# Routed rows of a mixture-of-experts layer: at most two row tiles gathered a unit, those of the last two batches among them

## The chip, the cores and the metric

The kernel runs on one core of one Trainium2 chip. The metric is the device time of one execution in microseconds (us). A core has five engines that work beside each other: TensorE (PE, matmuls; its weight loads are PEld), VectorE (DVE), ScalarE (ACT), GpSimd (POOL) and SyncE (SP, which here only issues transfers). Each takes its own instructions strictly in order and waits for the others by semaphores.

## The reference, cut to what matters

One transformer block on x of 16 batches of 512 tokens, 256 wide, all in float32:

```
xn  = layernorm(x)
attn = causal softmax attention of xn, 16 heads of 64, projected by Wo
gate values = top 2 of sigmoid(xn @ gate_w + gate_b) over 16 experts, divided by their sum
ffn = xn + shared_mlp(xn) + sum over the 2 chosen experts of value * expert_mlp(xn)
out = x + attn + ffn
```

An expert's MLP is silu(xn @ wg) * (xn @ wu) @ wd with 128 hidden columns. The kernel computes an expert only for the tokens that chose it. The change touches the last sum alone: the two expert rows of a token are fetched, multiplied by their gate values and added.

## The kernel before

The kernel works in units. A unit is one pair of heads of one batch: 16 batches x 8 pairs = 128 units (UNITS), and the program runs through steps u = -3 to 131 (STEPS). Every engine has its own loop over the same steps, so its instructions stand in step order, and within a step in the order that its loop writes. In a step u the engines do the following for attention.

- PE transposes the softmax weights of unit u (L686, groups t3, t1 and then t20), computes the scores of unit u + 1 (L697), the projections of unit u + 2 (L659, L672), a part of the output projection (L727) and at last the weighted sum of unit u (L711, "weigh"). In steps with u % 8 = 1 the shared MLP adds two groups (L743).
- DVE starts with split_out of unit u - 1 (L1002), which empties the PSUM bank of the weighted sum of unit u - 1, copies transposed weights, masks the scores and finds their maximum (L980), inverts the sums (L986) and splits projections.
- POOL multiplies the softmax weights of unit u + 1 by these inverses (normalise, L1306), first those of row blocks 3 and 1 (behind invert 31), then those of blocks 2 and 0 (behind invert 20). In steps with u % 8 = 6, 7, 0 or 1 it also prepares a quarter of the next batch's base (L1258, L1260) in between.

PSUM is a ring of eight banks handed out in program order; PE takes the next one and waits until its former holder was emptied. The first scores of step u come into the bank that held the weighted sum of unit u - 1, so they wait for split_out (L1002) on DVE.

The routed part runs beside attention. Tokens are scattered by expert into queued_rows, 79 tiles of slots are computed and stored as routed_rows (the last at step 89), and then the results are brought back: for each of 64 items (b, q), a tile of 128 tokens, POOL issues two indirect gathers of 128 x 256 floats (gather_rows, L1297, one for each chosen expert) at the very end of its step. DVE adds both, times their weights, at the very end of the next step (add_routed, L1183, two instructions an item, all first ones and then all second ones), directly ahead of its split_out. Four items have buffers (rows, two tiles of two items each), and item m may be gathered when item m - 4 was added.

For batches 0 to 13 the attention result was stored as partial_rows; it is loaded again as acc (load_acc, L574), the routed rows are added to acc, and store_out (L579) writes the output. The last two batches (LATE = 14) add the routed rows straight to base before the output projection does (add_out, L1016, waits for that), and store_attended (L564) writes it out at the end of the batch.

Which item is gathered in which step is the list ITEMS. For a late batch quarter q is due at step b * 8 - 2 + q: steps 110 to 113 for batch 14 and 118 to 121 for batch 15. The other 56 items wait in a queue in order and leave it from step 91 on. The steps of load_acc and store_out follow from ITEMS (a batch is stored two steps after the gather of its last item).

Of the kernel before, what the change touches and what calls it, by code (L numbers as in the profile page):

```python
# [30 lines left out]
B, T, D = 16, 512, 256  # L31
# [3 lines left out]
QT = T // P  # L35
NTOK = B * T
TT = NTOK // P
PAIRS = H // 2
# [264 lines left out]
def stream(nc, ins, dram, keep, out):  # L303

    with ExitStack() as ctx:
# [115 lines left out]
        LATE = B - 2  # L421
        ITEMS, waiting = [], [(b, q) for b in range(LATE) for q in range(QT)]
        for u in range(LAST_TICK + 2, UNITS + 4):
            for b in range(LATE, B):
                if 0 <= u - (b * PAIRS - 2) < QT:
                    ITEMS.append((u, b, u - (b * PAIRS - 2)))
            for _ in range(2):
                if waiting and u >= waiting[0][0] * PAIRS + 12:
                    ITEMS.append((u, *waiting.pop(0)))
        ITEM = {(b, q): m for m, (_, b, q) in enumerate(ITEMS)}  # L430
# [917 lines left out]
def program(nc, ins, out):  # L1348
    with ExitStack() as ctx:
        def sb(name, shape, dt=F32):  # L1350
            return ctx.enter_context(nc.sbuf_tensor(name, shape, dt))

        dram = {
            "xn": nc.dram_tensor("xn_rows", [B, P, QT, D], F32).ap(),
            "partial": nc.dram_tensor("partial_rows", [B, P, QT, D], F32).ap(),
            "experts": nc.dram_tensor("expert_rows", [E, P, HALVES * WROW], F32).ap(),
            "queued": nc.dram_tensor("queued_rows", [SLOTS, D], F32).ap(),
            "routed": nc.dram_tensor("routed_rows", [SLOTS, D], F32).ap(),
        }
        keep = {  # L1360
            "ident_r": sb("ident_r", [P, P], F32R),
            "mask": sb("mask", [P, T]),
            "wqk": sb("wqk_all", [P, PAIRS, 2, HALVES, KD, P], F32R),
            "wv": sb("wv_all", [P, HALVES, KD, H * DK], F32R),
            "wo": sb("wo_all", [P, HALVES, PAIRS, D], F32R),
            "shared": sb("shared_all", [P, HALVES, WROW], F32R),
            "weight": [sb(f"weight{n}", [P, TT]) for n in range(2)],
            "slot": [sb(f"slot{n}", [P, TT], I32) for n in range(2)],
            "weight_row": sb("weight_row", [P, SLOT_TILES], I32),
        }  # L1370
        keep["gates"] = nc.alloc_sbuf_tensor_at("gates", [P, TT, E], F32, offset=FLEX_AT)
        stage_a(nc, ins, dram, keep)
        stream(nc, ins, dram, keep, out)
# [21 lines left out]
```

How the kernel before makes its waits and increments, by code:

```python
            @block.sync  # L140
# [1 line left out]
                def load_x(b):  # L142
                    if b >= DEEP:
                        sp.wait_ge(xn_done, b - DEEP + 1)
                    sp.dma_start(x_in[b % DEEP][:, :, :], x_src[b]).then_inc(x_loaded[b % DEEP], DMA)
# [1 line left out]
                def store(b):  # L147
                    sp.wait_ge(xn_done, b + 1)
                    sp.dma_start(dram["xn"][b], xn[b % DEEP][:, :, :]).then_inc(xn_stored[b % DEEP], DMA)
# [12 lines left out]
                    if b + DEEP < B:  # L162
                        load_x(b + DEEP)
                    if b == len(loads):
                        for n, name in enumerate(("wg", "wu", "wd")):
                            src = ins["L0_ffn_shared_" + name]
                            to = shared_in[:, n * WPART:(n + 1) * WPART]
                            if n < 2:
                                to, src = to.rearrange("p (k f) -> p k f", k=KD), src.rearrange("(k p) f -> p k f", p=P)
                            sp.dma_start(to, src).then_inc(stage_loaded[len(loads)], DMA)
                for r in range(DEEP):
                    sp.wait_ge(xn_stored[r], B // DEEP * DMA)
# [1 line left out]
            @block.gpsimd  # L174
# [2 lines left out]
                pool.memset(eps[:, :], EPS).then_inc(made, 1)  # L177
                pool.memset(keep["mask"][:, :], 0.0).then_inc(made, 1)
                pool.wait_ge(made, 3)
                pool.affine_select(out=ident[:, :], in_=ident[:, :], compare_op=ALU.not_equal, fill=1.0, base=0,
```

## Time and profile before

| | us |
|---|---|
| median of three runs | 1945.4 |
| lowest and highest of them | 1942.23, 1946.08 |
| the profiled execution | 1945.6 |
| its span, first to last instruction | 1943.9 |
| PE busy in it | 1885.9 (97%) |
| DVE, ACT, POOL busy | 1402.0, 1222.1, 1021.0 |

The span is the trace's own time axis; 1.7 us of the execution lie outside of it. A busy share is the share of the span in which the engine worked on something. The granted clock is the clock that TensorE got, 1.00 for the full 2.4 GHz and 0.50 for 1.2 GHz; in a stretch it is the mean over that stretch.

### The profile page before, as it was taken

To read this page: it belongs to the slowest core of one execution; us is meant where nothing else is said; L and a number is where in the kernel's file an instruction comes from. 1 tells how busy PE (TensorE), PEld (TensorE's weight loads), DVE (VectorE), ACT (ScalarE), POOL (GpSimd) and SP (SyncE) were. 2 spreads that over 40 slices of the span, in tenths; PEclk is the share of its full clock that TensorE was granted. 3 is DMA by queue.
4 is the path that set the end of the run, shared out by engine and by line. 5 is a ranking of instruction groups with operands and counts; after the bars stand their busy time and mean duration, and the time that the engine had idled before them with its cause. 6 is when DMAs were issued, how large, how long until landed. Compare 5 with 4: busy or idle time off the path is not lost.

```text
span 1943.9 us, 53517 instructions
## 1 busy us (share of the span) xinstructions
PE 1885.9 (97%) x20558; PEld 1744.8 (90%) x20558; DVE 1402.0 (72%) x4086; ACT 1222.1 (63%) x3340; POOL 1021.0 (53%) x1512
## 2 busy tenths in 40 slices
PE   6889999999999999999999999999999999999998
PEld 5878899999999998999999999999999999988897
DVE  7658886767677766767666667667667888888875
ACT  4356566766666665666666666666666666656564
POOL 2233437777777744343343344343435868687752
PEclk9999999999999999999999999999999999999999
DMA  9525422434343413545544455445422232424200
GB/s 256 188 105 180 155 92 85 137 113 144 115 145 113 135 43 124 170 143 180 170 152 156 166 164 173 146 155 191 155 78 76 86 121 88 121 88 126 72 23 12
DMA packets 158604, 249.92 MB, mean 129 GB/s; under 512 B 27281, under 2 KB 112529, under 8 KB 158353
## 3 DMA queue, kind: packets, MB, share of 16 engines
q1 hardware_dynamic: 134688, 150.79, 23.8%
q0 software_dynamic: 23664, 95.70, 15.2%
q8 instruction: 167, 2.74, 0.6%
q14 instruction: 85, 0.69, 0.1%
HBM read 151.54 MB, written 94.90 MB: 127 GB/s over the span
## 4 chain that ended last, share of the span: by engine, by line
PE 85%; POOL 4%; DVE 2%; issue 2%; ACT 1%; DMA 0%; POOLq 0%; SPq 0%; DVEq 0%
PE d_bank L659 18%; PE d_bank L711 14%; PE d_bank L697 12%; PE d_bank L686 10%; PE d_bank L727 9%; PE d_bank L672 8%; PE d_bank L785 6%; PE d_bank L772 3%; POOL d_probs L1306 3%; PE d_bank L743 2%; POOL d_rows L1297 1%; PE d_bank L795 1%; DVE d_probs L980 1%; PE d_bank L732 1%; PE d_bank L754 1%
## 5 line engine op out<-in xcount | busy, mean ns | idle before, releaser
L1306 POOL TENSOR_SCALAR d_probs<-d_probs,d_inverse 128x512 f32<-128x512 f32 (+3 forms) x1024 | 556.1, 558 | 738.8 <-DVE d_inverse L986 738.5
L854 ACT ACTIVATE d_probs<-d_probs,d_bias 128x512 f32<-128x512 f32 (+3 forms) x1024 | 562.6, 552 | 158.6 <-DVE d_bias L980 158.6
L980 DVE CUSTOM_DVE_ANT_0 d_probs<-d_bank,mask 128x512 f32<-128x512 f32 (+3 forms) x1024 | 430.3, 485 | 4.5 <-PE d_bank L697 4.0
L659 PE MATMUL d_bank<-d_xnt,wqk_all 128*128 128x512 f32 x1536 | 411.8, 404 | 1.5 <-DVE d_xnt L1033 1.5
L659 PEld LDWEIGHTS d_bank<-d_xnt,wqk_all 128*128 128x128 f32 x1536 | 273.4, 190 | 54.0 <-DVE d_xnt L1033 1.7
L711 PE MATMUL d_bank<-d_probs_t,d_v 128*64 128x128 f32 x5120 | 308.0, 275 | 0.0
L711 PEld LDWEIGHTS d_bank<-d_probs_t,d_v 128*64 128x64 f32 x5120 | 277.1, 137 | 17.1 <-issue 5.4
L697 PE MATMUL d_bank<-d_ks,d_qs 64*128 64x512 f32 (+3 forms) x3072 | 283.4, 331 | 8.3 <-issue 6.9
L697 PEld LDWEIGHTS d_bank<-d_ks,d_qs 64*128 64x128 f32 x3072 | 251.7, 192 | 24.4 <-issue 7.7
L686 PEld LDWEIGHTS d_bank<-ident_r,d_probs_moved 64*128 64x128 f32 x5120 | 223.5, 135 | 37.6 <-issue 37.3
L686 PE MATMUL d_bank<-ident_r,d_probs_moved 64*128 64x64 f32 x5120 | 239.1, 245 | 14.0 <-POOL d_probs L1306 13.5
L991 DVE TENSOR_TENSOR d_qs<-d_bank,d_qs 128x512 fp32r<-128x512 f32 x128 | 88.5, 692 | 201.2 <-ACT d_qs L860 201.2
L872 ACT ACTIVATE d_out_t<-d_bank 128x512 fp32r<-128x512 f32 x128 | 76.4, 597 | 242.9 <-PE d_bank L711 242.9
L847 ACT ACTIVATE d_probs_t<-d_bank 128x512 f32<-128x512 f32 (+1 forms) x384 | 188.2, 525 | 54.4 <-PE d_bank L686 40.6
L727 PEld LDWEIGHTS d_bank<-wo_all,d_out_t 128*128 128x128 f32 x1536 | 200.9, 190 | 12.2 <-issue 1.7
L973 DVE COPY d_probs_t<-d_bank 128x512 f32<-128x512 f32 (+1 forms) x384 | 206.5, 592 | 5.6 <-PE d_bank L686 5.3
L672 PEld LDWEIGHTS d_bank<-wv_all,d_xnt 128*128 128x128 f32 x1536 | 198.4, 189 | 11.0
L727 PE MATMUL d_bank<-wo_all,d_out_t 128*128 128x256 f32 x1536 | 206.5, 281 | 1.5 <-DVE d_out_t L1002 1.5
L672 PE MATMUL d_bank<-wv_all,d_xnt 128*128 128x256 f32 x1536 | 200.3, 280 | 0.0
L854 ACT ACTIVATION_READ_ACCUMULATOR d_probs<-d_probs,d_bias 128x1 f32 x1024 | 193.7, 189 | 0.0
L1002 DVE TENSOR_TENSOR d_out_t<-d_bank,d_out_t 128x512 fp32r<-128x512 f32 x128 | 88.3, 690 | 109.3 <-ACT d_out_t L872 108.7
L1297 POOL DMA_INDIRECT d_rows<-routed_rows,slot x128 | 132.0, 1031 | 34.6 <-issue 34.6
(122 smaller groups left out, 2291.7 us busy)
## 6 DMA issues: line engine op xcount, KB each, us to landing
queued_rows<-d_zeros SPq DMA_DIRECT2D x79, 256.0 KB, 2.4
d_x<-queued_rows SPq DMA_DIRECT2D x79, 256.0 KB, 3.3
routed_rows<-d_y SPq DMA_DIRECT2D x79, 256.0 KB, 2.3
expert_rows<-d_w SPq DMA_DIRECT2D x32, 384.0 KB, 3.1
a_x_in<-in_L_attn_x SPq DMA_DIRECT2D x16, 512.0 KB, 7.0
xn_rows<-a_xn SPq DMA_DIRECT2D x16, 512.0 KB, 4.8
d_normal<-xn_rows SPq DMA_DIRECT2D x32, 256.0 KB, 3.6
d_base<-in_L_attn_x SPq DMA_DIRECT2D x32, 256.0 KB, 3.0
```

The costliest lines, as they stand in the source:

```text
L659: last = pe.matmul(to[:, :], wqk[:, n % PAIRS, "qk".index(kind), wa, k, :], xnt[n // PAIRS % 2][:, xb, k, :], start=first, stop=(k == KD - ...
L672: last = pe.matmul(to[:, t * 2 * P:(t + 1) * 2 * P], xnt[b % 2][:, xa, k, tok * P:(tok + 1) * P], wv[:, wb, k, cols], start=(k == 0 and (x ...
L686: last = pe.transpose(to[r][:, off:off + DK].bitcast(F32R), moved[half(r), i, h, j * P:(j + 1) * P], ident[half(r), half(r)])
L697: last = pe.matmul(to[h][:, at * P:at * P + cols], qs[r][qa][half(h), i * P:(i + 1) * P], ks[r][kb][half(h), 0:cols], start=(n == 0), stop ...
L711: last = pe.matmul(to[half(h), i * P:(i + 1) * P], v[u // 2 % 2][:, j, col:col + DK], probs_t[fill][:, h, at + j, :], start=(j == 0), stop ...
L727: last = pe.matmul(to[:, s * D:(s + 1) * D], out_t[g % 2][oa][:, j, cols], wo[:, wb, g % 4 * GROUP + j, :], start=(j == 0 and n == 0), sto ...
L847: act.activation(probs_t[fill][:, :, :, half(0)], bank(f"t{fill}", u)[:, 0:2 * slots * DK].rearrange("p (h j n) -> p h j n", h=2, n=DK), A ...
L854: act.activation(part, part, ACT.Exp, bias=bias[:, i, h:h + 1], scale=-1.0, accum_out=total[which][:, at % 4:at % 4 + 1]).then_inc(exp_don ...
L973: dve.tensor_copy(probs_t[fill][:, :, :, half(1)], bank(f"t{fill}", u, 1)[:, 0:2 * slots * DK].rearrange("p (h j n) -> p h j n", h=2, n=DK ...
L980: dve.tensor_tensor_reduce(out=probs[:, i, h, 0:cols], in0=bank(f"s{fill}", u, h)[:, at * P:at * P + cols], in1=mask[:, T - cols:T], scale ...
L1297: pool.indirect_dma_start(out=rows[m % 4 // 2][:, m % 2 * 2 + n, :], out_offset=None, in_=dram["routed"][:, :], in_offset=bass.IndirectOff ...
L1306: pool.tensor_scalar(part, part, inverse[which][:, at % 4:at % 4 + 1], 1.0, ALU.mult, ALU.mult).then_inc(norm_done, 1)
```

## The change

Before, a step took the due quarter of a late batch and two items of the queue beside it, so three items in steps 110 to 113 and in step 118; the queue was then empty, and steps 119 to 121 had one item each. After, a due quarter counts as one of the two, so a step has at most two items.

```diff
         for u in range(LAST_TICK + 2, UNITS + 4):
-            for b in range(LATE, B):
-                if 0 <= u - (b * PAIRS - 2) < QT:
-                    ITEMS.append((u, b, u - (b * PAIRS - 2)))
-            for _ in range(2):
+            due = [(b, u - (b * PAIRS - 2)) for b in range(LATE, B) if 0 <= u - (b * PAIRS - 2) < QT]
+            ITEMS += [(u, *item) for item in due]
+            for _ in range(2 - len(due)):
                 if waiting and u >= waiting[0][0] * PAIRS + 12:
                     ITEMS.append((u, *waiting.pop(0)))
```

By this list the items (b, q) of each step are:

| steps | before | after |
|---|---|---|
| 91 to 109 | two a step, (0,0) to (9,1) | the same |
| 110, 111 | (14,0) (9,2) (9,3); (14,1) (10,0) (10,1) | (14,0) (9,2); (14,1) (9,3) |
| 112, 113 | (14,2) (10,2) (10,3); (14,3) (11,0) (11,1) | (14,2) (10,0); (14,3) (10,1) |
| 114 to 117 | (11,2) to (13,1), two a step | (10,2) to (12,1), two a step |
| 118 | (15,0) (13,2) (13,3) | (15,0) (12,2) |
| 119, 120, 121 | (15,1); (15,2); (15,3) | (15,1) (12,3); (15,2) (13,0); (15,3) (13,1) |
| 122 | none | (13,2) (13,3) |

The number of gathers (128) and of adds (128) stays. Batches 9 to 13 are stored one to four steps later, batch 13 at step 124 where it was at 120. No instruction of PE or ACT changes or moves. The changed file is one line shorter, so that what was L1297 is L1296 in it.

POOL, end of step 110 and first half of step 111, before. d_rows0 and d_rows1 are the two gather buffers, slot0 and slot1 the token's places with its two experts, inverse31 and inverse20 the inverses for the two halves of normalise.

```order
L1306 TENSOR_SCALAR d_probs<-d_probs,d_inverse20 128x128 x2
L1297 DMA d_rows1_994<-routed_rows,slot0 128x256
L1297 DMA d_rows1_994<-routed_rows,slot1 128x256
L1297 DMA d_rows1_994<-routed_rows,slot0 128x256
L1297 DMA d_rows1_994<-routed_rows,slot1 128x256
L1297 DMA d_rows0_993<-routed_rows,slot0 128x256
L1297 DMA d_rows0_993<-routed_rows,slot1 128x256
L1306 TENSOR_SCALAR d_probs<-d_probs,d_inverse31 128x512 x2
```

The same place after:

```order
L1305 TENSOR_SCALAR d_probs<-d_probs,d_inverse20 128x128 x2
L1296 DMA d_rows1_994<-routed_rows,slot0 128x256
L1296 DMA d_rows1_994<-routed_rows,slot1 128x256
L1296 DMA d_rows1_994<-routed_rows,slot0 128x256
L1296 DMA d_rows1_994<-routed_rows,slot1 128x256
L1305 TENSOR_SCALAR d_probs<-d_probs,d_inverse31 128x512 x2
```

Two gathers have left the place ahead of the next normalise; the same holds for steps 111, 112, 113 and 118.

DVE, end of step 111 (the adds of step 110's items) and the start of step 112, before; the names in brackets are the semaphores that an instruction waits for.

```order
L1183 SCALAR_TENSOR_TENSOR d_base0<-d_rows1_994,weight0,d_base0 128x256 [waits d_base_made,d_gathered2]
L1183 SCALAR_TENSOR_TENSOR d_acc1_1005<-d_rows1_994,weight0,d_acc1_1005 128x256 [waits d_acc_loaded1,d_gathered3]
L1183 SCALAR_TENSOR_TENSOR d_acc1_1005<-d_rows0_993,weight0,d_acc1_1005 128x256 [waits d_acc_loaded1,d_gathered0]
L1183 SCALAR_TENSOR_TENSOR d_base0<-d_rows1_994,weight1,d_base0 128x256 [waits d_first_added]
L1183 SCALAR_TENSOR_TENSOR d_acc1_1005<-d_rows1_994,weight1,d_acc1_1005 128x256 [waits d_first_added]
L1183 SCALAR_TENSOR_TENSOR d_acc1_1005<-d_rows0_993,weight1,d_acc1_1005 128x256 [waits d_first_added]
L1002 TENSOR_TENSOR d_out_t11<-d_bank4,d_out_t10 128x512 [waits d_w_hi]
```

The same place after:

```order
L1182 SCALAR_TENSOR_TENSOR d_base0<-d_rows1_994,weight0,d_base0 128x256 [waits d_base_made,d_gathered2]
L1182 SCALAR_TENSOR_TENSOR d_acc1_1005<-d_rows1_994,weight0,d_acc1_1005 128x256 [waits d_acc_loaded1,d_gathered3]
L1182 SCALAR_TENSOR_TENSOR d_base0<-d_rows1_994,weight1,d_base0 128x256 [waits d_first_added]
L1182 SCALAR_TENSOR_TENSOR d_acc1_1005<-d_rows1_994,weight1,d_acc1_1005 128x256 [waits d_first_added]
L1001 TENSOR_TENSOR d_out_t11<-d_bank4,d_out_t10 128x512 [waits d_w_hi]
```

Two adds have left the place ahead of split_out (L1002). In steps 120, 121 and 122 it is the other way round: there two adds came ahead of it where one item's stood, and in step 123 four where none stood.

## Rows read from the trace of the kernel before

**Rows 1.** The page: busy us and share of TensorE
```profile
PE 1885.9 (97%) x20558; PEld 1744.8 (90%) x20558; DVE 1402.0 (72%) x4086; ACT 1222.1 (63%) x3340; POOL 1021.0 (53%) x1512
```

**Rows 2.** Busy time by stretch (start:end length, busy us; PEclk, DMA, GB/s): units 104 to 107
```profile
1629.55:1641.49 11.94, 11.94 (x142) 10.94 (x140) 9.41 (x30) 7.99 (x23) 9.85 (x14) 1.00 0.44 135
1641.49:1656.46 14.97, 14.87 (x155) 13.15 (x153) 11.88 (x33) 8.85 (x24) 11.96 (x19) 1.00 0.13 37
1656.46:1668.73 12.27, 11.96 (x143) 10.94 (x142) 9.74 (x31) 7.99 (x23) 6.64 (x9) 1.00 0.49 155
1668.73:1681.56 12.83, 12.74 (x150) 11.72 (x148) 11.38 (x33) 8.60 (x24) 9.64 (x16) 1.00 0.48 140
```

**Rows 3.** The same view, columns PE, PEld, DVE, ACT, POOL: units 112 to 115
```profile
1730.54:1746.16 15.62, 13.45 (x142) 12.28 (x141) 12.12 (x32) 8.09 (x23) 13.82 (x19) 0.89 0.39 119
1746.16:1762.02 15.86, 14.88 (x155) 13.13 (x153) 12.76 (x35) 8.84 (x24) 13.90 (x20) 1.00 0.17 51
1762.02:1776.58 14.56, 13.46 (x144) 12.29 (x142) 11.22 (x34) 8.10 (x23) 10.19 (x14) 0.88 0.62 194
1776.58:1789.52 12.94, 12.58 (x152) 11.63 (x150) 11.48 (x34) 8.59 (x24) 8.96 (x14) 1.00 0.30 89
```

**Rows 4.** The same view: units 120 to 122
```profile
1838.39:1855.06 16.67, 14.48 (x142) 13.17 (x141) 11.88 (x32) 8.09 (x23) 10.95 (x17) 0.80 0.16 49
1855.06:1869.59 14.53, 14.53 (x154) 12.89 (x153) 10.56 (x30) 8.84 (x24) 9.11 (x15) 1.00 0.07 20
1869.59:1881.37 11.78, 11.78 (x142) 10.78 (x140) 9.18 (x29) 7.99 (x23) 4.75 (x8) 1.00 0.22 69
```

**Rows 5.** Timeline of TensorE (start, us, instructions, idle before and releaser), unit 112
```profile
1733.88 0.83 PE L686 MATMUL d_bank<-ident_r,d_probs_moved 64*128 64x64 f32 x16 [2.17 <-POOL d_probs L1306]
1734.52 3.42 PE L697 MATMUL d_bank<-d_ks,d_qs 64*128 64x512 f32 x24
1737.87 1.91 PE L659 MATMUL d_bank<-d_xnt,wqk_all 128*128 128x512 f32 x6
```

**Rows 6.** Timeline of TensorE, units 114 and 120
```profile
1764.95 3.11 PE L697 MATMUL d_bank<-d_ks,d_qs 64*128 64x512 f32 x24 [1.10 <-issue]
...
1841.75 1.20 PE L686 MATMUL d_bank<-ident_r,d_probs_moved 64*128 64x64 f32 x16 [2.19 <-POOL d_probs L1306]
1842.74 3.81 PE L697 MATMUL d_bank<-d_ks,d_qs 64*128 64x512 f32 x24
```

**Rows 7.** Timeline of TensorE, units 104 and 106
```profile
1631.38 2.13 PE L697 MATMUL d_bank<-d_ks,d_qs 64*128 64x512 f32 x24
1633.44 1.65 PE L659 MATMUL d_bank<-d_xnt,wqk_all 128*128 128x512 f32 x6
...
1658.60 2.13 PE L697 MATMUL d_bank<-d_ks,d_qs 64*128 64x512 f32 x24 [0.31 <-issue]
```

**Rows 8.** Costliest groups: the gathers on GpSimd (busy us, mean ns of one, idle before)
```profile
L1297 POOL DMA_INDIRECT d_rows<-routed_rows,slot x128 | 132.0, 1031 | 34.6 <-issue 34.6
```

**Rows 9.** Timeline of GpSimd, steps 103 (first row) and 111
```profile
1624.32 2.27 POOL L1306 TENSOR_SCALAR d_probs<-d_probs,d_inverse 128x512 f32<-128x512 f32 x4 [0.72 <-DVE d_inverse L986]
...
1727.22 2.27 POOL L1306 TENSOR_SCALAR d_probs<-d_probs,d_inverse 128x512 f32<-128x512 f32 x4
...
1731.24 2.49 POOL L1306 TENSOR_SCALAR d_probs<-d_probs,d_inverse 128x384 f32<-128x384 f32 x4
```

**Rows 10.** Timeline of VectorE, first instruction of steps 114 and 122
```profile
1764.16 0.69 DVE L1002 TENSOR_TENSOR d_out_t<-d_bank,d_out_t 128x512 fp32r<-128x512 f32 x1
...
1870.34 0.69 DVE L1002 TENSOR_TENSOR d_out_t<-d_bank,d_out_t 128x512 fp32r<-128x512 f32 x1
```

**Rows 11.** Busy time by stretch: two us inside unit 120
```profile
1840.00:1842.00 2.00, 0.25 (x5) 0.28 (x5) 2.00 (x5) 0.14 (x1) 1.84 (x4) 0.71 0.01 4
```

**Rows 12.** Transfers: loads of acc (median us to landing); the timeline's last stores of acc
```profile
d_acc<-partial_rows SPq DMA_DIRECT2D x28, 256.0 KB, 2.9
1815.51 27.84 SPq L579 DMA_DIRECT2D out<-d_acc  x4
```

## The prediction

> **What bounds the kernel now.** The page comes first: TensorE is busy for 1885.9 of 1943.9 us [rows 1], so that 58 us of waits are all that a change of order alone can win, besides matmuls that run slower than they could. PE's own instructions don't change here, so only those two matter. Next I cut the stretch from step 104 to step 122 into units, each from PE's first transpose (L686) to that of the next unit. A step is found by its marks: GpSimd's first routed gathers must be step 91's, they end as PE starts unit 92, and every eighth unit has the two groups of L743. The programme of PE repeats every eight units, so unit 104 is the twin of 112 and of 120, 105 that of 113 and 121, 106 that of 114 and 122, 107 that of 115. The reader is to compare the lengths of twins. Units 104 to 107, with two items a step, last 11.94, 14.97, 12.27 and 12.83 us at full clock, PE idle for 0, 0.10, 0.31 and 0.09 of them [rows 2]. Units 112 to 115, behind the three-item steps 110 to 113, last 15.62, 15.86, 14.56 and 12.94 [rows 3]; PE is idle for 2.17, 0.98, 1.10 and 0.36, and two of them have a mean clock of 0.89 and 0.88. Unit 120, behind three-item step 118, lasts 16.67 with 2.19 idle and a clock of 0.80 [rows 4]. Units 110, 111 and 116 to 119 have their twins' lengths within 0.1 us and are not shown.
>
> The timelines then say why. A gather holds GpSimd for 1.03 us and has 0.27 us of issue before it (34.6 over 128) [rows 8], so 1.30. In a step with two items and a prepared base GpSimd still waits 0.72 us for DVE's inverse before it normalises [rows 9]: it has room to spare, but under one gather. With a third item it has 2.6 us more to do and falls behind; in step 111 normalise starts at 1727.22 with no wait, 3.3 us before PE starts unit 112, where in step 103 it starts 5.2 us before unit 104 (1624.32 against 1629.55) [rows 2, 9], the second half runs from 1731.24 to 1733.73 [rows 9], and PE's t20 transposes of unit 112, which need it, start at 1733.88 after 2.17 us [rows 5]. DVE is the second path: split_out stands behind the adds, and the first scores behind split_out. At unit 114 it starts at 1764.16 and ends at 1764.85 [rows 10], and PE's scores start at 1764.95 after 1.10 us of idleness [rows 6]; in its twin 106, with four adds in place of six, this wait is 0.31 [rows 7].
>
> Each of the three waits above 1 us is followed by a stretch at 1.2 GHz. The 24 score matmuls (L697) take 3.42, 3.11 and 3.81 us there [rows 5, 6] and 2.13 at full clock [rows 7]; the six of L659 take 1.91 and 1.65 [rows 5, 7]. For unit 112 this adds up: 2.17 + 1.29 + 0.26 = 3.72, against 15.62 - 11.94 = 3.68 between the twins.
>
> **The change part by part.** *Steps 110 to 113.* Each loses two gathers on GpSimd (2.6 us) and two adds on DVE, and then has just what steps 102 to 105 have: two items, a quarter of a base. It enters from two-item steps, as they do. So units 112 to 115 should get the lengths of 104 to 107: 58.98 - 52.01 = 6.97 us less. That two of a step's adds go to base and not to acc changes neither their shape nor their number, and base was made earlier in the same step on GpSimd, ahead of the gathers.
>
> *Step 118.* It loses two gathers and two adds. Unit 120 should get its twin's 11.94: 16.67 - 11.94 = 4.73 less.
>
> *Steps 119 to 122.* They get 2, 2, 2 and 4 gathers more, and DVE's steps 120 to 123 as many adds. Here something is given back. Units 121 and 122 last 14.53 and 11.78 now [rows 4], with two adds ahead of split_out, and 14.97 and 12.27 in their twins with four [rows 2]: 0.44 + 0.49 = 0.93 us more. Split_out of step 122 starts 0.75 us after the unit's start now (1870.34 - 1869.59) [rows 10, 4]; in step 114, behind six adds, it was 2.14. Unit 123 has no turn of a next batch and 11.78 us as unit 122; behind its four adds but without the shared MLP's work it is like unit 104, which has no wait, so I take nothing for it. Its upper bound is the 0.49 of unit 122. GpSimd has no base to prepare in step 122, so its four gathers fit as they do in step 106.
>
> *SP.* Stores and loads of acc for batches 9 to 13 move by one to four steps. A load of acc lands after 2.9 us [rows 12] and is issued two steps (over 23 us) ahead of the first add that needs it, nearly as before. In step 114, where load_acc(12) stood between the pieces of the next batch's normal rows, nothing of acc is left in the queue. The last store of acc is issued by 1843.35 now [rows 12] and by about 1885 after; the span ends near 1933, when base of batch 15 is stored, so that is hidden by some 45 us. The four row buffers never bind: with two items a step, item m - 4 belongs to step u - 2 and was added at the end of step u - 1.
>
> Sum: 6.97 + 4.73 - 0.93 = 10.77 us. The profiled execution took 1945.6, so 1934.8; it lies 0.2 above the median of 1945.4, which I leave aside.
>
> The clock can be priced in another way. In the whole stretches the lost clock is (1 - 0.89) x 15.62 = 1.72, (1 - 0.88) x 14.56 = 1.75 and (1 - 0.80) x 16.67 = 3.33 us, 6.80 in all. PE's idle time there is 6.80 as well (2.17 + 0.98 + 1.10 + 0.36 + 2.19), of which the twins keep 0.50. The Trainium skill, "TensorE: Matmul & The Clock Gate", section "HAM oscillation — how this bites in real kernels", prices throttled time at one half of its length and adds it to the waits; by that the gain would be 6.80 + 6.30 - 0.93 = 12.2 us and the time 1933.4. The rows speak for less: in 1840 to 1842 the clock is already at 0.71 while PE works for only 0.25 us [rows 11], and idle time at half clock costs nothing. I keep the twins' difference, which holds both effects, and take 1933.4 as a bound.
>
> **The rivals.**
> *The slow clock does not hang on these waits* (0.05). If the chip lowered TensorE's clock at such times anyway, only the waits would go: 6.30 - 0.93 = 5.4, so 1940.2. For it speaks that a wait of 1.10 us is short for such a cost. Against it: all three slow stretches of these nineteen units begin right at one of the three longest waits, and the 0.98 us of unit 113, which are in pieces, bring none [rows 3]. The same section of the Trainium skill's page ties a fall of the clock to long waits for data, so by it these short ones would not be the cause and the time would be 1940.2; the trace does not bear it out.
>
> *A wait is left at the new place* (0.07). DVE's step 121 has the shared MLP's splits and now four adds. Should its split_out come as late as in step 114, PE would wait 1.10 and lose clock, and unit 122 would be as long as 114 and not as 106: 14.56 - 12.27 = 2.29 more, so 1937.1. Against it: the twin shows 0.31 with the same work [rows 7].
>
> *GpSimd has no room in four two-item steps of which it prepares base* (0.03). If the 0.72 us were used up, by gathers or normalises that take longer next to DVE's adds, waits like unit 120's (4.73) would come back, one at each of the two places: 1934.8 + 9.5 = 1944.3, no measurable change. Against it: steps 102 to 105 hold the same work, and the wait for DVE is there at 0.72 and not shrinking to zero.
>
> *Slower* (0.03). Items of late batches and of acc now share steps 119 to 121, where each step had a late one alone. DVE takes adds in order, so an acc load that comes late would hold the late item's second add, split_out behind it and PE's scores behind that. This decides only when a load takes more than the two steps, over 23 us against 2.9 [rows 12]; then each of four units would lose as much as unit 120 did, 18.9 us, and the time would be 1953.7. SP would have to be blocked for that long.
>
> That the change doesn't do what it says is excluded by the two engines' order shown above.
>
> **How the numbers follow.** The forecast of 1934.8 has a chance of 0.82. Its own range: 1933.4 from the clock's other price, and less if the phase of later waits falls well; the three runs before span 3.85 us, half of it each way gives 1932.9 to 1936.7. To leave no more than 2 in 10 out, the range takes in the left-over wait at 1937.1 with a little of its spread, and as much below: 1931.8 to 1938.3. A measurement of this kernel tells about 0.2%, 3.9 us, from no change: faster is below 1941.5, and holds the forecast, the left-over wait and the clock rival, 0.94. Within it lies GpSimd's rival, 0.03; slower has 0.03.
>
> **What would show it.** In the changed kernel's timeline of TensorE, no wait for POOL's d_probs in units 112, 113 and 120; units 112 to 115 within 0.3 us of 11.94, 14.97, 12.27, 12.83; unit 120 at 11.94, 121 and 122 at 14.97 and 12.27 with a wait of about 0.3 before L697; clock 1.00 throughout. On GpSimd, a wait of about 0.7 us for DVE's inverse in steps 111 to 113 and 119 to 121. The prediction is wrong if a clock below 1.00 stands in a unit without a wait, if a new wait above 1 us appears in units 121 to 124, or if units before 110, which nothing here touches, change by more than 1 us.

## The result

| kernel | executions | median us | mean us | lowest, highest | ratio to before, 95% interval |
|---|---|---|---|---|---|
| before, beside the first result | 7 | 1944.71 | 1943.8 | 1940.06, 1946.08 | |
| before, beside the experiments | 54 | 1944.27 | 1944.5 | 1940.35, 1951.70 | |
| changed, beside the first result | 7 | 1936.5 | 1936.7 | 1934.76, 1938.48 | 0.9961 [0.9951, 0.9971] |
| changed, a second and a third time | 6, 6 | 1937.65, 1937.07 | 1936.7, 1936.9 | 1931.82, 1939.11 | 0.9963 [0.9950, 0.9976], 0.9960 [0.9943, 0.9977] |

The change makes the kernel faster by 0.4%: 1944.5 - 1936.7 = 7.8 us in the means of the 54 and of all 19 executions, give or take about 1 us by their scatter, where 10.8 was forecast. The first profiled execution of the changed kernel took 1934.76 us with a span of 1933.0, against 1945.6 and 1943.9, so this one pair of profiles differs by the forecast 10.8 us; the means do not.

The busy times of TensorE by stretch (columns as in [rows 2]) show where they went. First units 112 to 115 of the changed kernel, then 120 to 123:

```profile
1730.06:1741.95 11.89, 11.89 (x142) 10.96 (x140) 9.36 (x30) 7.99 (x23) 9.83 (x14) 1.00 0.17 46
1741.95:1756.90 14.95, 14.86 (x154) 13.14 (x152) 11.85 (x33) 8.85 (x24) 11.94 (x19) 1.00 0.34 106
1756.90:1769.23 12.33, 12.03 (x143) 10.98 (x142) 9.80 (x32) 7.98 (x23) 6.69 (x9) 1.00 0.43 130
1769.23:1782.15 12.92, 12.58 (x151) 11.64 (x150) 11.33 (x32) 8.59 (x24) 10.24 (x16) 1.00 0.31 84
1831.05:1842.99 11.94, 11.94 (x144) 10.94 (x142) 9.41 (x30) 7.99 (x23) 9.86 (x14) 1.00 0.17 46
1842.99:1857.96 14.97, 14.87 (x154) 13.15 (x152) 11.86 (x33) 8.85 (x24) 11.96 (x19) 1.00 0.25 72
1857.96:1870.23 12.27, 11.97 (x142) 10.95 (x140) 9.74 (x31) 7.99 (x23) 6.64 (x9) 1.00 0.28 87
1870.23:1882.43 12.20, 12.12 (x144) 11.04 (x142) 10.75 (x32) 7.51 (x22) 9.17 (x14) 1.00 0.15 45
```

The second number of a row is the unit's length. Units 112 to 115 last 52.09 us where they lasted 58.98 [rows 3], with a full clock throughout; unit 120 lasts 11.94 where it lasted 16.67 [rows 4]. Units 121 and 122 last 14.97 and 12.27, a little more than before, as their twins do [rows 2]. Unit 123 lasts 12.20; before it lasted 11.78. The second and third profiles of the changed kernel have the same lengths within 0.2 us: 52.11 and 51.94 for units 112 to 115, 11.98 and 11.88 for unit 120, 12.36 and 12.36 for unit 123.

On GpSimd the wait for DVE's inverse is back in step 111, at its step-103 length of 0.7 us [rows 9]:

```profile
1723.07 1.00 POOL L1296 DMA_INDIRECT d_rows<-routed_rows,slot  x1 [0.30 <-issue]
1724.77 2.27 POOL L1305 TENSOR_SCALAR d_probs<-d_probs,d_inverse 128x512 f32<-128x512 f32 x4 [0.70 <-DVE d_inverse L985]
```

What is left in TensorE's timeline is short. Units 114 and 122 have the wait ahead of the scores that the twin 106 has too [rows 7]:

```profile
1759.04 2.11 PE L696 MATMUL d_bank<-d_ks,d_qs 64*128 64x512 f32 x24 [0.30 <-issue]
...
1860.10 2.14 PE L696 MATMUL d_bank<-d_ks,d_qs 64*128 64x512 f32 x24 [0.30 <-issue]
```

Unit 115 has one of 0.34 us for GpSimd's d_probs, and in the second and third profiles unit 123 has such a wait too, here in the second:

```profile
1873.11 0.83 PE L685 MATMUL d_bank<-ident_r,d_probs_moved 64*128 64x64 f32 x16 [0.40 <-POOL d_probs L1305]
```

### The profile page after: what moved, and what is told of

Read it like the earlier page. It is cut to its first block, busy times and chain, and to the rows that moved or that the text cites. A ratio compares the mean times of both kernels' runs of the same rounds, so it can differ in the third digit from the quotient of the medians.

```text
span 1933.0 us, 53516 instructions
## 1 busy us (share of the span) xinstructions
PE 1879.6 (97%) x20558; PEld 1739.2 (90%) x20558; DVE 1399.1 (72%) x4086; ACT 1221.4 (63%) x3340; POOL 1021.4 (53%) x1512
## 4 chain that ended last, share of the span: by engine, by line
PE 88%; DVE 3%; POOL 2%; issue 1%; ACT 1%; DMA 0%; POOLq 0%; SPq 0%; DVEq 0%
PE d_bank L658 18%; PE d_bank L710 14%; PE d_bank L696 13%; PE d_bank L685 11%; PE d_bank L726 9%; PE d_bank L671 9%; PE d_bank L784 6%; PE d_bank L771 3%; PE d_bank L742 2%; POOL d_probs L1305 2%; PE d_bank L794 1%; DVE d_probs L979 1%; PE d_bank L731 1%; DVE d_probs_t L972 1%; PE d_bank L753 1%
## 5 line engine op out<-in xcount | busy, mean ns | idle before, releaser
L710 PE MATMUL d_bank<-d_probs_t,d_v 128*64 128x128 f32 x5120 | 307.8, 275 | 0.0
L710 PEld LDWEIGHTS d_bank<-d_probs_t,d_v 128*64 128x64 f32 x5120 | 276.9, 137 | 17.0 <-issue 5.2
L696 PE MATMUL d_bank<-d_ks,d_qs 64*128 64x512 f32 (+3 forms) x3072 | 278.9, 328 | 7.1 <-issue 5.7
L696 PEld LDWEIGHTS d_bank<-d_ks,d_qs 64*128 64x128 f32 x3072 | 247.8, 189 | 22.7 <-issue 6.4
L685 PE MATMUL d_bank<-ident_r,d_probs_moved 64*128 64x64 f32 x5120 | 239.4, 245 | 11.3 <-POOL d_probs L1305 10.3
L726 PEld LDWEIGHTS d_bank<-wo_all,d_out_t 128*128 128x128 f32 x1536 | 200.9, 190 | 12.2 <-issue 1.7
L671 PEld LDWEIGHTS d_bank<-wv_all,d_xnt 128*128 128x128 f32 x1536 | 198.1, 189 | 10.8
L1296 POOL DMA_INDIRECT d_rows<-routed_rows,slot x128 | 132.0, 1031 | 34.3 <-issue 34.3
```

Of the source, the lines that this page charges most:

```text
L671: last = pe.matmul(to[:, t * 2 * P:(t + 1) * 2 * P], xnt[b % 2][:, xa, k, tok * P:(tok + 1) * P], wv[:, wb, k, cols], start=(k == 0 and (x ...
L685: last = pe.transpose(to[r][:, off:off + DK].bitcast(F32R), moved[half(r), i, h, j * P:(j + 1) * P], ident[half(r), half(r)])
L696: last = pe.matmul(to[h][:, at * P:at * P + cols], qs[r][qa][half(h), i * P:(i + 1) * P], ks[r][kb][half(h), 0:cols], start=(n == 0), stop ...
L710: last = pe.matmul(to[half(h), i * P:(i + 1) * P], v[u // 2 % 2][:, j, col:col + DK], probs_t[fill][:, h, at + j, :], start=(j == 0), stop ...
L726: last = pe.matmul(to[:, s * D:(s + 1) * D], out_t[g % 2][oa][:, j, cols], wo[:, wb, g % 4 * GROUP + j, :], start=(j == 0 and n == 0), sto ...
L1296: pool.indirect_dma_start(out=rows[m % 4 // 2][:, m % 2 * 2 + n, :], out_offset=None, in_=dram["routed"][:, :], in_offset=bass.IndirectOff ...
```

## The experiments

### One place alone

The due items of batch 15 count, those of batch 14 don't, so steps 110 to 113 keep three items.

```diff
-            for _ in range(2 - len(due)):
+            for _ in range(2 - sum(b == B - 1 for b, _ in due)):
```

> Only batch 15's due items count as one of the two, so steps 110 to 113 keep three items and steps 118 to 121 have two, two, one and one. Theory (each place costs by itself): unit 120 shrinks from 16.7 to 11.9 us, units 112 to 115 stay at 15.6, 15.9, 14.6 and 12.9, units 121 and 122 stay at 14.5 and 11.8; so 4.7 us less than before in the profile, about 1941. Rival (the clock falls on its own there): only the wait of 2.2 us goes, a stretch below full clock stays in unit 120 or 121, about 1943.4.

Measured: median 1941.35 of 11 executions, ratio 0.9982 [0.9973, 0.9991]; mean 1940.9, 3.6 us below that of before. Units 112 and 120 of its profile:

```profile
1726.65:1742.35 15.70, 13.47 (x143) 12.31 (x142) 12.11 (x32) 8.10 (x23) 13.90 (x19) 0.89 0.40 118
1834.69:1846.67 11.98, 11.98 (x143) 10.99 (x142) 9.45 (x30) 7.99 (x23) 9.92 (x14) 1.00 0.17 46
```

Unit 112 is as long as before and unit 120 is mended, clock and all. So the place in unit 120 costs by itself, and its slow clock went with its wait, which is against the rival that it falls by itself. Unit 121 was expected to stay at 14.5 us and lasts 14.96: by this list step 119 has two items, so that four adds stand ahead of its split_out as in the twin.

### GpSimd's gathers alone

The changed kernel with two more gathers in each of the five steps. The gathers are extra work into a buffer that is free by then, and nobody reads them.

```diff
+        FULL = [110, 111, 112, 113, 118]
...
+                    if u in FULL:
+                        if FULL.index(u):
+                            pool.wait_ge(extra, FULL.index(u) * 2 * DMA)
+                        for n in range(2):
+                            pool.indirect_dma_start(
+                                out=y[:, n, :], out_offset=None, in_=dram["routed"][:, :],
```

> The changed kernel with two more gathers on GpSimd at the end of steps 110 to 113 and 118, into a buffer that nobody reads; DVE's adds stay at four. So GpSimd has the load of before and DVE that of after. Theory A (GpSimd's gathers alone make units 112, 113 and 120 long): PE waits about 2 us for POOL's d_probs in units 112 and 120 and loses clock behind it, units 112 and 120 at 15 to 16.5 us, while unit 114, whose wait came from DVE's adds, stays near 12.3; the time is about 8 us above the changed kernel's. Theory B (both are needed, since DVE's adds next to normalise are what slowed it): waits below 1 us and less than 3 us in all.

Measured: median 1941.41 of 12, ratio 0.9985 [0.9976, 0.9994]; mean 1941.2, 4.5 us above the changed kernel's 1936.7, where 8 were expected. TensorE's waits in units 112, 113, 114, 115 and 120, and then the windows of units 112 and 120:

```profile
1734.13 0.84 PE L686 MATMUL d_bank<-ident_r,d_probs_moved 64*128 64x64 f32 x16 [1.86 <-POOL d_probs L1306]
1748.17 0.84 PE L686 MATMUL d_bank<-ident_r,d_probs_moved 64*128 64x64 f32 x16 [0.49 <-POOL d_probs L1306]
1764.03 2.13 PE L697 MATMUL d_bank<-d_ks,d_qs 64*128 64x512 f32 x24 [0.49 <-issue]
1775.73 0.83 PE L686 MATMUL d_bank<-ident_r,d_probs_moved 64*128 64x64 f32 x16 [0.40 <-POOL d_probs L1306]
1839.14 0.84 PE L686 MATMUL d_bank<-ident_r,d_probs_moved 64*128 64x64 f32 x16 [1.86 <-POOL d_probs L1306]
```

```profile
1731.09:1746.51 15.42, 13.56 (x143) 12.40 (x142) 11.10 (x31) 8.10 (x23) 13.63 (x19) 0.89 0.18 53
1836.11:1851.45 15.34, 13.48 (x142) 12.28 (x140) 11.00 (x31) 8.09 (x23) 12.63 (x19) 0.89 0.12 36
```

In the profile theory A holds: the two gathers alone bring units 112 and 120 back to 15.4 and 15.3 us, with 1.86 us of wait of the 2.17 and 2.19 of before, and unit 114 stays near its twin. From the start of unit 91 to that of unit 127 this profile is 7.1 us longer than the mean of the changed kernel's three (455.97 against 448.92), near the 8 expected. It is the second slowest of the 12 executions (1944.45 us), so the price of 8 holds for it and not for the mean.

### DVE's adds alone

The kernel before, with both gathers of the late item left out in the same five steps. These items are added from rows that an earlier item left in the buffer, so that part of the output is other data; the adds are all there.

```diff
+        LEFT = [m for m, (u, b, q) in enumerate(ITEMS) if b == LATE or (b, q) == (B - 1, 0)]
...
-                    for n in range(2):
+                    for n in () if m in LEFT else (0, 1):
```

> The kernel before, with the two gathers of the late item left out in steps 110 to 113 and 118, so these items are added from stale rows; GpSimd has the load of after, DVE the six adds of before. Theory A: no wait for POOL's d_probs in units 112 and 120, but the first scores wait for split_out behind six adds: 1.1 to 1.2 us in each of units 112, 114 and 120, with 1.2 to 1.6 us of lost clock behind those that the clock follows; units 112, 114 and 120 each 1.2 to 2.7 us over their twins, the time 4 to 7 us above the changed kernel's. Theory B (DVE's adds matter in unit 114 alone): only unit 114 is long, by 2.3 us.

Measured: median 1940.2 of 12, ratio 0.9975 [0.9966, 0.9985]; mean 1939.4, 2.7 us above the changed kernel's, where 4 to 7 were expected. Its waits in units 112, 113, 114, 115 and 120:

```profile
1734.09 3.06 PE L699 MATMUL d_bank<-d_ks,d_qs 64*128 64x512 f32 x24 [0.70 <-issue]
1747.93 2.12 PE L699 MATMUL d_bank<-d_ks,d_qs 64*128 64x512 f32 x24 [0.34 <-issue]
1763.82 2.13 PE L699 MATMUL d_bank<-d_ks,d_qs 64*128 64x512 f32 x24 [1.09 <-issue]
1776.83 2.13 PE L699 MATMUL d_bank<-d_ks,d_qs 64*128 64x512 f32 x24 [0.79 <-issue]
1839.21 2.14 PE L699 MATMUL d_bank<-d_ks,d_qs 64*128 64x512 f32 x24 [0.79 <-issue]
```

No wait for POOL's d_probs is left in these units, and the scores wait in all three places: 0.70 and 0.79 us in units 112 and 120, less than the 1.1 to 1.2 expected, and 1.09 in unit 114, which is the 1.10 of before [rows 6]. So unit 114's wait was DVE's, and the waits in units 112 and 120 were GpSimd's with DVE close behind. Only unit 112 (14.21 us) is as far above its twin as theory A had it; units 114 and 120 last 13.05 and 12.87.

The single loads cost 4.5 and 2.7 us in the means against the changed kernel, but the two figures don't stand on the same list. This run has the list of before, whose units 121 to 123 are together 1.5 us shorter than the changed kernel's. With these 1.5 us added, an estimate, DVE's load cost 4.2 us, GpSimd's 4.5, and both together, which is the kernel before, 7.8 + 1.5 = 9.3.

The rows hold something on the clock as well. Behind 0.70 us the scores take 3.06 us, so the clock was slow (0.50 to 0.51 from 1735 to 1738 us); behind 1.09 us they take 2.13, the full-clock length [rows 7]. In before, the same 1.10 us had 3.11 behind it [rows 6].

### The kernel before, profiled twice more

Nothing is edited.

> The kernel before, profiled once more. Theory (the first profile was one with much lost clock at the three places, and that is why the forecast gain was too large): the waits in units 112, 113, 114, 120 come back at the same lengths within 0.1 us, while the stretches at 1.2 GHz behind them do not all come back; units 112, 114 and 120 together are 1 to 5 us shorter than 46.85. Rival (places and clock are fixed): the same lengths within 0.5 us.

> The same again, a third profile of the kernel before: the waits at the same places and lengths, the lost clock behind them different from one profile to the next.

Both took one execution: 1944.95 and 1945.83 us. Units 112, 114 and 120 of the first:

```profile
1730.69:1746.35 15.66, 13.52 (x144) 12.46 (x142) 12.11 (x32) 8.09 (x23) 13.86 (x19) 0.89 0.37 119
1762.26:1776.89 14.63, 13.54 (x142) 12.41 (x140) 11.49 (x34) 8.09 (x23) 10.28 (x14) 0.88 0.62 193
1838.78:1854.38 15.60, 13.50 (x143) 12.24 (x142) 11.53 (x32) 8.09 (x23) 10.87 (x17) 0.89 0.18 52
```

The waits are the same within 0.1 us. The three units sum to 45.89 us, and to 45.90 in the third profile, against the 46.85 of the first: 0.95 less, all of it in unit 120, whose mean clock was 0.80 in the first profile and is 0.89 in the two others. That is just under the 1 to 5 us that I expected, and twice the 0.5 of the rival, so neither was right. In these three profiles the slow stretches behind the waits are there each time.

### The changed kernel again

> The changed kernel once more, beside the kernel before, to see how far each kernel's own executions scatter and whether the granted clock goes with it. Theory: the scatter comes from waits early in the program that are there in both kernels and that are followed by a stretch at 1.2 GHz in some executions and not in others. Then length and mean clock go together: each 0.001 less of the mean clock costs about 1.9 us (0.001 x 1935), and the difference of the two kernels at equal clock is smaller than 10.8 us by what the clock itself gave. Expected medians 1936.5 and 1944.7. Rival: the scatter has another source; then executions of one kernel with equal clock differ by 2 us or more.

> The changed kernel once more, on the same chip and beside the same runs of before, for a better mean and a third profile. Theory: units 91 to 126 as in its first two profiles within 0.5 us, and what differs lies before unit 91 and behind unit 127, where short waits are followed by 3.4 or 6.8 us at 1.2 GHz; median 1936 to 1938, mean about 7.8 us below the mean of before. Rival: the changed steps themselves differ between executions by 1 us or more.

The medians came within 1.2 us of what was expected (table above). The theory of the third profile held: from the start of unit 91 to that of unit 127 the changed kernel takes 448.79, 449.00 and 448.97 us in its three profiles, and the kernel before 458.94, 458.03 and 458.19. Over 19 executions of the changed kernel and 54 of the kernel before, the mean granted clocks are 0.9927 and 0.9906. At equal clock the difference is smaller: at 0.992, 11 executions of the changed kernel have a mean of 1937.9 and 9 of before 1943.0, 5.1 us apart. But the rival came true as well: at one listed clock, which has only three digits, executions of before lie 4.4 us apart (22 at 0.990, from 1942.99 to 1947.36) and 7.0 us (16 at 0.991, from 1940.35 to 1947.32), where a step of 0.001 is worth 1.9. The mean clock alone doesn't account for the time.

The profiles show where executions of one kernel part. Unit 49 is one such place; the first row is the first profile of before, the second its second profile:

```profile
737.34:759.62 22.28, 19.27 (x174) 17.37 (x173) 12.86 (x34) 10.66 (x28) 9.47 (x16) 0.85 0.38 125
736.97:761.11 24.14, 20.68 (x175) 18.75 (x174) 12.86 (x34) 10.66 (x28) 9.46 (x16) 0.79 0.35 114
```

Over all eleven profiles of this study unit 49 takes 21.08 to 24.42 us and unit 67 takes 17.54 to 21.07, and no edit touches either. Another such place is PE's last stretch, from the first transpose of unit 127 to the end of the span. It takes 17.6 us in the first profile of the changed kernel, 19.1 in the second and 19.2 in the third; in the three profiles of before it takes 17.8, 17.8 and 17.9. That stretch in the second profile of the changed kernel:

```profile
1919.57 1.20 PE L685 MATMUL d_bank<-ident_r,d_probs_moved 64*128 64x64 f32 x16 [1.31 <-POOL d_probs L1305]
1920.70 2.93 PE L726 MATMUL d_bank<-wo_all,d_out_t 128*128 128x256 f32 x12
1923.56 3.60 PE L710 MATMUL d_bank<-d_probs_t,d_v 128*64 128x128 f32 x40
```

and in its first:

```profile
1918.10 1.16 PE L685 MATMUL d_bank<-ident_r,d_probs_moved 64*128 64x64 f32 x16 [1.31 <-POOL d_probs L1305]
1919.19 2.75 PE L726 MATMUL d_bank<-wo_all,d_out_t 128*128 128x256 f32 x12
1921.87 2.40 PE L710 MATMUL d_bank<-d_probs_t,d_v 128*64 128x128 f32 x40
```

The wait of 1.31 us ahead of it is the same; the 40 matmuls of L710 take 3.60 us in one and 2.40 in the other. That the changed kernel reaches its end some 10 us earlier is not the reason. With GpSimd's gathers alone the program reaches unit 127 at 1923.56 us, and the stretch is a long one (19.1 us):

```profile
1930.27 3.72 PE L711 MATMUL d_bank<-d_probs_t,d_v 128*64 128x128 f32 x40
```

The spread kernel below gets there at 1909.60, the earliest of all, and has a short one (17.7). With DVE's adds alone it is long (19.0), and in the two other experiments short. What decides it is not known.

### A better place for DVE's adds

The changed kernel, with the first item's two adds moved from ahead of split_out to ahead of the q split in the middle of the step, where DVE waits for ScalarE. Nothing else moves.

```diff
+                    done = [m for m, item in enumerate(ITEMS) if item[0] == u - 1]
+                    for m in done[:1]:
+                        add_routed(m, 0)
+                        add_routed(m, 1)
                     if there("q", u):
                         split_projected("q", u)
...
                     for part in range(2):
-                        for m in done:
+                        for m in done[1:]:
                             add_routed(m, part)
```

> The changed kernel with one edit on DVE: the first item's two adds stand ahead of the q split in the middle of the step, where DVE waits 1.2 to 2.2 us for ScalarE anyway, and only the second item's two adds stay ahead of split_out. Theory (adds right ahead of split_out cost PE): units with u % 8 = 1, 2 and 3 from 97 on lose 0.44, 0.5 and about 0.1 to 0.4 us each, unit 123 goes from 12.2 back to 11.8; about 1.2 us for each of four rounds of eight, so 3 to 5 us below the changed kernel, 1932 to 1934. Rival (GpSimd is the tighter one, and a gather that lands late now holds the q split and with it invert 20, normalise and the next transposes): waits for POOL's d_probs appear in units 112, 113, 120 and 121 and the time is the changed kernel's or above.

Measured: median 1929.08 of 5 (1925.77 to 1930.54), ratio 0.9920 [0.9906, 0.9934]. Its mean of 1929.0 is 7.7 us below the changed kernel's 1936.7, more than the 3 to 5 expected. The two kernels ran on different chips; the mean of before was 1944.8 us beside this run and 1944.5 and 1944.4 beside the changed kernel's, so the chips don't make the difference. Units 112, 113, 114 and then 120, 121, 122:

```profile
1727.49:1739.29 11.80, 11.80 (x142) 10.85 (x140) 9.84 (x29) 7.99 (x23) 10.24 (x15) 1.00 0.16 47
1739.29:1753.87 14.58, 14.58 (x154) 13.04 (x153) 11.91 (x33) 8.85 (x24) 11.83 (x18) 1.00 0.34 109
1753.87:1765.65 11.78, 11.78 (x142) 10.79 (x140) 10.53 (x31) 7.99 (x23) 7.29 (x11) 1.00 0.41 136
1826.70:1838.51 11.81, 11.81 (x143) 10.86 (x142) 9.84 (x29) 7.99 (x23) 10.25 (x15) 1.00 0.16 46
1838.51:1853.07 14.56, 14.56 (x154) 13.01 (x153) 11.90 (x33) 8.84 (x24) 11.80 (x18) 1.00 0.26 74
1853.07:1864.85 11.78, 11.78 (x142) 10.78 (x140) 10.53 (x31) 7.99 (x23) 7.29 (x11) 1.00 0.29 90
```

TensorE is busy for the whole of each unit; the 0.30 us wait of units 114 and 122 is gone, and with it what slowed units 112, 113, 120 and 121. In its profile no wait of PE above 0.2 us is left from unit 92 to unit 126. From the start of unit 95 to the start of unit 124 the spread kernel takes 359.37 us and the changed kernel 366.63: 7.3 us less, about 2.0 for a round of eight units, where I had counted 1.2. This is the fastest kernel of the study.

### The list of before with the adds so placed

> The list of before (three items in steps 110 to 113 and 118) with the edit on DVE of the spread kernel, so that each three-item step has the first item's adds in its middle and four adds, not six, ahead of split_out. Theory (both engines' paths count, GpSimd's cannot be mended on DVE): units 95 to 111 as short as in the spread kernel, but the waits for POOL's d_probs in units 112 and 120 stay at 1.5 to 2.2 us with slow clock behind them, unit 114 near 11.8; the time is 6 to 9 us above the spread kernel's 1929, 1935 to 1938. Rival (once DVE is relieved, GpSimd's third item fits): no wait above 0.5 us in 112 and 120, and the time is within 2 us of 1929.

Measured: median 1942.01 of 11, ratio 0.9978 [0.9967, 0.9990]; mean 1940.7, which is 11.7 us above the spread kernel's 1929.0 and 3.7 below that of before, where the time was expected 6 to 9 above the spread kernel's. Its waits in units 112, 113 and 114, and in unit 120:

```profile
1731.32 0.84 PE L686 MATMUL d_bank<-ident_r,d_probs_moved 64*128 64x64 f32 x16 [2.32 <-POOL d_probs L1309]
1745.65 0.83 PE L686 MATMUL d_bank<-ident_r,d_probs_moved 64*128 64x64 f32 x16 [0.81 <-POOL d_probs L1309]
1762.31 3.39 PE L697 MATMUL d_bank<-d_ks,d_qs 64*128 64x512 f32 x24 [1.28 <-issue]
...
1838.49 1.21 PE L686 MATMUL d_bank<-ident_r,d_probs_moved 64*128 64x64 f32 x16 [2.33 <-POOL d_probs L1309]
```

The waits for GpSimd stand, even longer than in before. Unit 114 was expected to be mended and is not. Its step 113 on DVE shows why the adds did not help there:

```profile
1754.06 2.71 DVE L1183 SCALAR_TENSOR_TENSOR d_base<-d_rows,weight,d_base 128x256 f32<-128x256 f32 x2
1756.69 0.68 DVE L991 TENSOR_TENSOR d_qs<-d_bank,d_qs 128x512 fp32r<-128x512 f32 x1
```

The two early adds take 2.71 us, at a moment when GpSimd, being late, normalises (from 1753.32 us on for 2.27); the q split and all that follows starts behind them. With the adds so placed, the list of items is worth 11.7 us in the means and not 7.8, and 13.1 in the profiles from unit 91 to unit 127, against 9.5. The profiles say why: units 112 to 115 and 120 are as long with three items as before (75.49 us against 75.02), but with two items they are 1.6 us shorter than in the changed kernel, and the 1.5 us that the change gave back in units 121 to 123 are not given back here.

## Why the prediction was right, and what was mis-sized

**What bounds the kernel.** Right. In five steps GpSimd had 2.6 us more to do than in a two-item step, where it has about 0.7 to spare, and DVE had two adds more; the two experiments with one load each show both paths, GpSimd in units 112 and 120 and DVE in unit 114, as read from the timelines.

**Units 112 to 115 and 120.** Right. The twins gave 6.97 and 4.73 us, the first pair of profiles 6.89 and 4.73. In the means of three profiles each they are 6.99 and 4.05, since unit 120 was about 1 us longer in the profile that the forecast was read from (16.67) than in the two later ones (15.60 and 15.67).

**What is given back.** Units 121 and 122 take 0.44 and 0.49 us more, exactly as their twins said. Unit 123 was taken at nothing and takes 0.42 in the first profile and 0.58 in each of the two others, so that the bound of 0.49 held in the first alone. What failed is the choice of its twin. Unit 104 has no wait. Unit 99 stands in unit 123's place of the eight, and in the first profile of before it waits 0.32 us for GpSimd's d_probs; so does unit 123 now (0.40 us, row above). In the spread kernel the wait is gone and the unit lasts 11.78, so it hangs on the adds ahead of split_out.

**The sum.** 10.77 us were forecast, and the means differ by 7.8. The median of 1936.5 lies in the range of 1931.8 to 1938.3 and in the own range of 1932.9 to 1936.7, whose upper edge the mean of 1936.7 touches; single executions reach from 1931.82 to 1939.11, so half of the scatter of three runs was too little for it. The shortfall of 3.0 us has three pieces, in the means of three profiles of each kernel. From unit 91 to unit 127 the change wins 458.39 - 448.92 = 9.5 us, 1.3 less than forecast; 0.5 of it is unit 123 and 0.6 unit 120. In parts that the change doesn't touch the changed kernel loses 0.5: 0.8 at the end, less 0.4 ahead of unit 91. So the profiles are 9.0 us apart. The last 1.2 us lie between the profiled executions and all of them: the three of before are 0.9 above the mean of the 54 and the three of the changed kernel 0.2 below that of the 19. That is no more than the scatter brings. That the first pair of profiled executions agrees with the forecast to 0.1 us was luck.

The term that was mis-sized is the lost clock. It was 10.77 - 5.37 = 5.4 us in the forecast, with 5.37 for the waits. Less what unit 123 gives back the waits are 4.8 us; this leaves 9.5 - 4.8 = 4.7 for the clock in the profiles' changed steps and about 3 in the means. The executions at equal clock, 5.1 us apart, agree with these waits, though they are few and their clocks have three digits. I had taken one profile's lost clock as the price of every execution. How the lost clock of the executions without a profile spreads over the units can't be seen.

**A sign of being wrong that was no sign.** The prediction was to be wrong if units before 110 changed by more than 1 us. Some did between the first two profiles, unit 0 from 14.74 to 15.98 us and unit 4 from 13.41 to 14.92. But the kernel before does the same by itself: unit 0 takes 14.74, 16.15 and 14.81 in its three profiles, and unit 49 takes 22.28, 24.14 and 24.14. The bound was too tight for such places; from unit 91 to unit 110 every profile of the two kernels takes 239.4 to 239.7 us.

**The clock's other price.** The sum by half of the throttled time, 12.2 us, was further off than the twins' difference.

**The rivals.** That the slow clock does not hang on the waits is refuted in its strong form: in the spread kernel's profile the clock is full in every unit from 92 to 126, where no wait above 0.2 us is left, and in the kernel with batch 15 alone mended it goes from unit 120 and stays in unit 112. It holds in a weaker one, since a wait of about 1 us has a slow stretch behind it in one execution and none in another. The wait left at a new place (unit 122) did not come, nor did GpSimd's lack of room: it waits for the inverse 0.70 or 0.71 us in steps 111 to 113 and 119 to 121. SP's stores and loads of acc never showed; the last store of acc is issued at 1883 us, near the 1885 forecast, and the span ends 50 us later:

```profile
1883.41 1.25 SPq L578 DMA_DIRECT2D out<-d_acc  x2
```

## What to carry to other kernels

Where a program repeats, find the twin of each disturbed period and take the difference of their lengths: in the first pair of profiles it priced units 112 to 115 and 120 to 122 within 0.1 us. The twin must stand in the same place of the period; the one unit that was priced by another neighbour was off by 0.4 to 0.6. A queue of small jobs at the end of a step is best capped by the engine's free time in that step, here under one gather of 1.3 us on GpSimd, and the jobs belong where the engine waits anyway and not right ahead of the instruction that frees a bank for TensorE: on top of the first (7.8 us) the second was worth as much again (7.7), but alone, on the list of before, only 3.7. A gain that is partly lost clock should be taken from several profiles, the untouched parts included, and a single pair that agrees with the forecast proves little.

## What the runs showed of the hardware that was not expected

A wait of TensorE of about the same length may or may not be followed by matmuls at 1.2 GHz. In one and the same kernel, the one before, unit 67 has it both ways, in the first profile and in the second:

```profile
1058.43 3.18 PE L697 MATMUL d_bank<-d_ks,d_qs 64*128 64x512 f32 x24 [0.82 <-issue]
1060.14 2.14 PE L697 MATMUL d_bank<-d_ks,d_qs 64*128 64x512 f32 x24 [0.83 <-issue]
```

Between kernels it is 1.10 us with 3.11 us for 24 score matmuls in the kernel before, 1.09 us with 2.13 in the one with DVE's load alone, and 0.70 us with 3.06. The same 1.31 us wait at the end of the program had 2.40 or 3.60 us of L710 behind it.

Adding routed rows on DVE takes 0.48 us while GpSimd only issues gathers, and up to 1.83 us beside its normalise (the add at 1754.06 above, whose two take 2.71):

```profile
1858.13 0.48 DVE L1182 SCALAR_TENSOR_TENSOR d_acc<-d_rows,weight,d_acc 128x256 f32<-128x256 f32 x1
```

```profile
L1183 DVE SCALAR_TENSOR_TENSOR d_base<-d_rows,weight,d_base x16: 475/762/1833, 1723.8 to 1874.6; 128x256 f32<-128x256 f32 x16
```

The first row is the changed kernel's timeline of DVE in unit 122, the second the list of before with the spread adds (minimum, median and maximum in ns). The Trainium skill, "SBUF — State Buffer", section "SBUF: two separate sides", says that GpSimd and an operation of VectorE with two SBUF inputs share a port pair that one of them holds for its whole instruction; the rows agree with it, but no run here took GpSimd's instruction away to show it.
